# A DLRM tower with two CIN layers on eight cores: gathers in step with the products, a slot that begins with three products, the second tile stored and fetched, and three more split jobs early on

## The chip, the cores and the metric

The kernel runs on the 8 cores of one Trainium2 chip. Every core does the same program on its own 256 of the 2048 rows of the batch, and the cores exchange nothing. The time is that of the slowest core, in microseconds (us) on the device, as the median of several runs. PE is TensorE, DVE is VectorE, ACT is ScalarE, POOL is GpSimd, SP is the engine that here only issues DMAs. Cores 0 to 3 are one die and cores 4 to 7 the other.

## The reference, cut to what matters

```python
e = stack([tbl_f[ids[:, f]] for f in range(39)], axis=1)     # (2048, 39, 16), fp32, from tables in HBM

def _cin_layer(h, h0, W, b):
    z = einsum('bhd,bmd->bhmd', h, h0)                       # every pair of a row of h and a row of h0
    z = z.reshape(z.shape[0], -1, z.shape[-1])
    return relu(einsum('oc,bcd->bod', W, z) + b)             # 128 outputs

y0 = _cin_layer(e, e, W0, b0)                                # 39*39 pairs
next_hidden, direct0 = y0[:, :64, :], y0[:, 64:, :]
direct1 = _cin_layer(next_hidden, e, W1, b1)                 # 64*39 pairs
z = sum(concatenate([direct0, direct1], axis=1), axis=-1)    # (2048, 192)
h = concatenate([z, dense_ctx], axis=1)                      # 208 features
y = relu(relu(h @ W_top1 + b_top1) @ W_top2 + b_top2) @ W_top3
```

## The kernel before, in words

A core's 256 rows are cut into nine tiles: 16 rows, seven times 32 rows, 16 rows. A tile of 32 rows is 512 columns (rows times 16 dimensions), one of 16 rows 256. A tile u goes this way:

- **Gather.** POOL fetches its 39 (padded to 40) features from the tables by indirect DMAs of 128 rows each, into `xg`: 5 for tile 0 and tile 8, 10 for the others.
- **Store, fetch, load.** SP stores `xg` as `feature_rows` in HBM (line L392), fetches it back turned, features on partitions, as `xf` (L398), and loads it replicated, 32 partitions for each feature, as `xm` (L408: four DMAs of 640 KB, two buffers). For tiles 0 and 1, `turn` writes `xf` straight from `xg`, one small DMA for each gather (L382), without the way through HBM.
- **x.** ACT rounds `xf` into the high part of `xt` (`x_high`, L490), and DVE or POOL adds the low part (`x_low`, L365).
- **q jobs (layer 0).** PE broadcasts sums of two features into PSUM (`broadcast`, L697), ACT squares them (L503) into `z`, and PE multiplies by the weights into `y0p` (`weigh`). A square of a sum stands for the product of a pair. There are four q jobs a tile, q0 to q3, the last one small.
- **Hidden rows.** ACT adds the bias and cuts at zero (`layer0_out`, L517 and L518), DVE makes the low part (`y_low`, L611), PE replicates the 64 hidden rows over partitions into `y2` in two halves (`spread`, L706).
- **p jobs (layer 1).** DVE multiplies `xm` by `y2` (`product`, L604) into `z`, PE weighs it into `y1p`. There are ten p jobs a tile, p0 to p9; p0 to p4 use the first half of `y2`, p5 to p9 the second.

A job is weighed in one of two ways. A **whole** one takes two fp32 matmuls (four records at L725). A **split** one takes six fp32r matmuls on a high part `zh` (ACT, L506 or L569) and a low part `zl` (L359 on DVE or POOL, `split_low`): L735, L736, L742.

The work goes in slots t = 0 to 8. In slot t the p jobs of tile t, the q jobs of tile t+1 and the x of tile t+2 are done, in an order that the list `ORDER` writes out, the same for every engine. PE weighs a job `LAG` = 5 jobs after it was due in that list (3 in slot 0), `z` has nine buffers, so a product waits until the job nine before it is weighed, and DVE takes a job's low part two jobs later. In its round `TOP_LOAD_AT` = 3, which ends with the load of tile 2 before and of tile 3 now, SP also loads the weights of the dense layers, 1 MB.

```python
GATHER_AHEAD = 3
GATHERS_AT = (0, 0, 1, 1, 2, 3, 4, 5, 6, 7)      # after which product each gather of a slot stands
Y0_AT = ORDER.index(LAST_Q) + LAG + 1            # where ACT takes layer0_out
```

In the kernel before, POOL gathers tiles 0, 1 and 2 at once (25 gathers), and then the gathers of tile t+3 in slot t, two after product p0, two after p1, and so on to p7.

Of the kernel before, what the change touches and what calls it, by code (L numbers as in the profile page):

```python
# [58 lines left out]

ORDER = [("q", 0), ("q", 1), ("p", 0), ("p", 1), ("q", 2), ("p", 2), ("q", 3), ("p", 3), ("p", 4),  # L60
         ("x", 0), ("p", 5), ("p", 6), ("p", 7), ("p", 8), ("p", 9)]

AHEAD = [("p", 0), ("p", 1), ("p", 2)]
ORDER_FIRST = AHEAD + [job for job in ORDER if job not in AHEAD]
LAST_Q = ("q", NQ // 2)
# [4 lines left out]

GATHER_AHEAD = 3
GATHERS_AT = (0, 0, 1, 1, 2, 3, 4, 5, 6, 7)
POOL_FROM = 2
POOL_LOW = POOL_LATE = [("p", 3), ("p", 7)]
POOL_LAST = [("p", 1), ("p", 4), ("p", 7)]
X_POOL = 6


WHOLE_HEAD = [("q", 0), ("q", 1), ("q", 2)]
WHOLE_EARLY = [job for job in ORDER if job != LAST_Q]  # L80
WHOLE = WHOLE_LATE = [("q", 0), ("q", 2), ("p", 0), ("p", 1), ("p", 2), ("p", 4), ("p", 6), ("p", 8)]
WHOLE_LAST = [("p", 0), ("p", 2)]
LAG = 5
# [5 lines left out]
NX = 3  # L89
TURNED = 2  # L90
W1_HALVES = (slice(0, NP1 // 2), slice(NP1 // 2, NP1))
TURN_AT = (4,)
Y_LOW_AT = 13
Y_SPREAD_AT = (2, 5)
TOP_LOAD_AT = 3
Y0_AT = ORDER.index(LAST_Q) + LAG + 1
Y1_AT = 5
X_LOW_AT = ORDER.index(("x", 0)) + 3

# [19 lines left out]

def order(t):  # L120
    return ORDER_FIRST if t == 0 else ORDER


def load_parts(u):
    return ((0, 2), (2, NG1)) if u == 0 else ((0, 4), (4, NG1)) if u == 1 else ((0, NG1),)

# [12 lines left out]

ZJ = [(t, job) for t in range(-1, NT) for job in order(t) if job[0] != "x" and tile_of(t, job) is not None]  # L140
HEAD = [tj for tj in ZJ if tj[0] < 0]
# [11 lines left out]

def by_slot(t, early, first, late, last):
    return early if t < POOL_FROM else first if t < NT - GATHER_AHEAD else late if t < NT - 1 else last


def whole(t, job):
    return job in (WHOLE_HEAD if t < 0 else by_slot(t, WHOLE_EARLY, WHOLE, WHOLE_LATE, WHOLE_LAST))


def on_pool(t, job):
    return job in by_slot(t, [], POOL_LOW, POOL_LATE, POOL_LAST) and not whole(t, job)

# [53 lines left out]
def dlrm_cin_tower(nc, table, idx_d, qa_d, qb_d, w1_d, sel_d, pairs_d, b0_d, b1_d,  # L218
                   t1_d, bt1_d, t2_d, bt2_d, t3_d, dense_d, xtile, out):
    with ExitStack() as ctx:  # L220
# [148 lines left out]
        def _(sp):  # L369
# [25 lines left out]
            def fetch(u):  # L395

                sp.wait_ge(s_xt, u - 1)
# [3 lines left out]
            def load(u, chosen=(0, 1)):  # L401

                if u >= 2:
                    sp.wait_ge(s_prod, N_PROD[u - 2, LAST_P])
                for part, (g0, g1) in enumerate(load_parts(u)):
                    for m in range(XG) if part in chosen else ():
# [12 lines left out]
            load(1, (0,))  # L419
            for u in range(2, NT):  # L420
                store(u)
                sp.wait_ge(s_store[u % 2], 16 * (u // 2 + 1))
                fetch(u)
                load(u - 1, (1,) if u == 2 else (0, 1))
                if u == TOP_LOAD_AT:
                    sp.wait_ge(s_zero, 2)
                    sp.dma_start(htb[0:DENSE, :], dense_d).then_inc(s_top, 16)
                    sp.dma_start(t1s[:, :, :], t1_d).then_inc(s_top, 16)
                    sp.dma_start(t2s[:, :, :], t2_d).then_inc(s_top, 16)
                    sp.dma_start(t3s[:, :], t3_d).then_inc(s_top, 16)  # L430
                    sp.dma_start(bt1s[:, :], bt1_d).then_inc(s_top, 16)
                    sp.dma_start(bt2s[:, :], bt2_d).then_inc(s_top, 16)
            load(NT - 1)
            for part, columns in enumerate((slice(0, EARLY), slice(EARLY, B))):
# [5 lines left out]
        def _(pool):  # L440
# [9 lines left out]
            pool.wait_ge(s_index, 1)  # L450
            for u in range(GATHER_AHEAD):
                for g in range(NG[u]):
                    gather(u, g)

            done = 0
            for t in range(NT):
                for n, job in enumerate(order(t)):
                    if job[0] == "p" and t + GATHER_AHEAD < NT and job[1] in GATHERS_AT:

                        pool.wait_ge(s_prod, N_PROD[t, job])  # L460
                        for g in range(NG[t + GATHER_AHEAD]):
                            if GATHERS_AT[g] == job[1]:
                                gather(t + GATHER_AHEAD, g)
                    if n == X_LOW_AT and X_POOL <= t + 2 < NT:

                        pool.wait_ge(s_lo_p, done)
                        x_low(pool, t + 2)
                        pool.wait_ge(s_xt, t + 3)
                    if tile_of(t, job) is not None and on_pool(t, job):
                        split_low(pool, t, job, s_lo_p)  # L470
                        done = N_LO_P[t, job]

# [7 lines left out]
        def _(act):  # L480
# [80 lines left out]
            for t in range(NT):  # L561
                for n, job in enumerate(order(t)):
                    u = tile_of(t, job)
# [27 lines left out]
        def _(dve):  # L591
# [57 lines left out]
            for t in range(NT):  # L649
                for n, job in enumerate(order(t)):  # L650
                    if job[0] != "x" and tile_of(t, job) is not None:
                        if job[0] == "p":
                            product(t, job)
                        if t == n == 0:
# [33 lines left out]
        def _(pe):  # L688
# [199 lines left out]
```

## Time and profile before

| | |
|---|---|
| time before, median of 3 runs | 251.35 us (249.18 to 253.56) |
| the profiled execution's own time | 249.67 us |
| its span, slowest core (core 2) | 247.9 us |
| spans of the eight cores | 239.6 to 247.9 us |
| busy share of the span, PE / DVE / POOL / ACT | 85% / 63% / 49% / 39% |
| DMA moved by the core | 26.89 MB, mean 108 GB/s |

The span runs from a core's first instruction to its last one; the profiled execution's own time is 1.8 us more than the longest span. "Idle before, releaser" in a timeline row says how long the engine waited ahead of that instruction and what ended the wait. "Remote" or "another core or an unknown queue" is a signal for which the profile has no sender.

### The profile page before, as it was taken

Reading aid. Unit: us, or ns where it says so; the run is one execution under the profiler, and the core shown is the slowest. Engines: PE = TensorE matmul, PEld = TensorE weight load, DVE = VectorE, ACT = ScalarE, POOL = GpSimd, SP = SyncE. Lnnn points to the kernel's source line nnn. Section 1 sums busy time; section 2 is a strip of 40 time slices with the busy share of each in tenths; the row PEclk is TensorE's granted clock in tenths of the full one; section 3 lists DMA queues with packets and bytes.
Section 4 is the critical chain, followed back from the end, with each engine's and each line's share of the span. In section 5 each row is a group of like instructions: output and inputs, shape, how many; then the busy total and the mean of one; then the engine's idle time right before and its main releaser. Section 6 shows DMA issues by size and latency. Waiting matters only on the chain.

```text
span 247.9 us, 2161 instructions; the slowest of 8 cores (239.6 to 247.9 us)
## 1 busy us (share of the span) xinstructions
PE 211.0 (85%) x720; PEld 132.6 (54%) x720; DVE 156.4 (63%) x168; ACT 96.5 (39%) x134; POOL 121.0 (49%) x103
## 2 busy tenths in 40 slices
PE   0228116569999999999999999999999999998996
PEld 0217105336744545566466646655665566566985
DVE  2133207034795398789967886886698669957802
ACT  2127021052522425345635635364535344424612
POOL 3778775504385067817883888478004301603300
PEclk9999755759999999999999999999999999999999
DMA  6484746671389958953694589289859995000000
GB/s 126 115 230 102 132 89 115 108 169 18 45 118 189 262 55 117 209 101 51 147 207 67 61 199 189 39 73 195 159 57 109 198 186 96 3 0 0 0 0 4
DMA packets 29546, 26.89 MB, mean 108 GB/s; under 512 B 15292, under 2 KB 19444, under 8 KB 29534
## 3 DMA queue, kind: packets, MB, share of 16 engines
q1 hardware_dynamic: 26542, 24.64, 54.6%
q0 software_dynamic: 2560, 0.66, 3.8%
q10 hardware_dynamic: 432, 1.45, 1.8%
q8 instruction: 6, 0.10, 0.2%
q14 instruction: 6, 0.05, 0.1%
HBM read 25.96 MB, written 0.66 MB: 107 GB/s over the span
## 4 chain that ended last, share of the span: by engine, by line
PE 75%; another core or an unknown queue 9%; ACT 4%; DVE 4%; DMA 3%; issue 2%; POOL 1%; SPq 1%; ACTq 0%
PE y1p L725 32%; PE y0p L725 12%; PE y1p L742 5%; PE y1p L735 5%; PE y1p L736 5%; PE bb L697 5%; DMA qb<-in_qb 3%; DVE z L604 2%; ACT z L503 2%; PE y L706 1%; PE y0p L763 1%; PE bb L777 1%; ACT ph L541 1%; PE y0p L735 1%
## 5 line engine op out<-in xcount | busy, mean ns | idle before, releaser
L443 POOL DMA_INDIRECT xg<-in_table,idx x80 | 83.2, 1040 | 60.7 <-DVE z L604 41.9
L604 DVE TENSOR_TENSOR z<-xm,y 128x1024 f32<-128x1024 f32 (+1 forms) x90 | 95.7, 1098 | 15.3 <-PE y L706 11.1
L725 PE MATMUL y1p<-z,w1s 128*128 128x512 f32 (+1 forms) x232 | 98.5, 557 | 0.7 <-ACT r L524 0.7
L725 PEld LDWEIGHTS y1p<-z,w1s 128*128 128x128 f32 x232 | 44.9, 195 | 35.6 <-issue 30.4
L359 POOL TENSOR_TENSOR zl<-z,zh 128x1024 fp32r<-128x1024 f32 (+1 forms) x15 | 33.0, 2200 | 45.8 <-ACT zh L569 45.5
L503 ACT ACTIVATE z<-bb 128x1024 f32<-128x1024 f32 (+2 forms) x35 | 28.5, 838 | 51.0 <-PE bb L697 37.1
L569 ACT ACTIVATE zh<-z 128x1024 fp32r<-128x1024 f32 (+1 forms) x32 | 30.3, 951 | 35.1 <-DVE z L604 35.1
L697 PE MATMUL bb<-xt,sel 103*128 103x512 f32 (+1 forms) x61 | 29.3, 558 | 13.7 <-DVE xt L365 8.4
L725 PE MATMUL y0p<-z,qw 128*128 128x512 f32 (+1 forms) x84 | 38.1, 589 | 0.0
L359 DVE TENSOR_TENSOR zl<-z,zh 128x1024 fp32r<-128x1024 f32 (+1 forms) x23 | 26.0, 1132 | 6.2 <-ACT zh L569 6.2
L725 PEld LDWEIGHTS y0p<-z,qw 128*128 128x128 f32 x84 | 18.0, 216 | 15.1 <-issue 12.6
L697 PEld LDWEIGHTS bb<-xt,sel 103*128 103x128 f32 x61 | 12.6, 215 | 24.0 <-issue 17.2
L735 PE MATMUL y1p<-zh,ph 128*128 128x512 f32 (+1 forms) x64 | 24.5, 389 | 0.0
L611 DVE TENSOR_TENSOR yhl<-r,yhl 64x512 fp32r<-64x512 f32 (+1 forms) x9 | 9.0, 999 | 24.1 <-ACT r L518 19.0
L736 PE MATMUL y1p<-zh,pl 128*128 128x512 f32 (+1 forms) x64 | 23.1, 366 | 0.0
L706 PE MATMUL y<-yhl,sel 128*128 128x512 f32 (+1 forms) x18 | 10.3, 582 | 9.8 <-issue 9.8
L517 ACT ACTIVATE yhl<-y0p,bias 64x512 fp32r<-64x512 f32 (+1 forms) x9 | 5.7, 636 | 33.0 <-PE y0p L732 16.1
L742 PE MATMUL y1p<-zl,ph 128*128 128x512 f32 (+1 forms) x64 | 18.4, 369 | 0.0
L356 DVE TENSOR_TENSOR zh<-z,zh 32x512 fp32r<-32x512 f32 (+1 forms) x9 | 5.6, 624 | 17.4 <-ACT zh L506 14.2
L735 PEld LDWEIGHTS y1p<-zh,ph 128*128 128x128 f32 x64 | 12.0, 188 | 5.2 <-issue 3.3
L736 PEld LDWEIGHTS y1p<-zh,pl 128*128 128x128 f32 x64 | 12.1, 189 | 2.4 <-issue 0.5
L742 PEld LDWEIGHTS y1p<-zl,ph 128*128 128x128 f32 x64 | 11.5, 188 | 2.1
(63 smaller groups left out, 127.7 us busy)
## 6 DMA issues: line engine op xcount, KB each, us to landing
xm<-feature_rows SPq DMA_DIRECT2D x24, 640.0 KB, 15.7
xm<-feature_rows SPq DMA_DIRECT2D x8, 256.0 KB
xm<-feature_rows SPq DMA_DIRECT2D x4, 384.0 KB
xg<-in_table,idx POOLq DMA_INDIRECT x80
w1s<-in_w ACTq DMA_DIRECT2D x2, 640.0 KB
xm<-feature_rows SPq DMA_DIRECT2D x4, 320.0 KB, 6.7
feature_rows<-xg SPq DMA_DIRECT2D x7, 80.0 KB
t1s<-in_t SPq DMA_DIRECT2D x1, 512.0 KB
```

The source lines that it names most:

```text
L359: engine.tensor_tensor(zl[to], z[at], zh[to].bitcast(F32), ALU.subtract).then_inc(s_lo, 1)
L443: pool.indirect_dma_start(xg[:, k, :], None, table, bass.IndirectOffsetOnAxis(idx[:, k:k + 1], 0))\
L503: last = act.activation(z[at], added, ACT.Square)
L569: act.activation(zh[split_used((t, job))], z[used((t, job))], ACT.Copy).then_inc(s_hi, 1)
L604: dve.tensor_tensor(z[at], xm[:, t % 2, 2 * j:2 * j + 2, c], y2[:, v, c].unsqueeze(1).to_broadcast([P, 2, cols(t)]), ALU.mult).then_inc(s_ ...
L611: dve.tensor_tensor(yhl[direct, c], r0[hidden, c], yhl[hidden, c].bitcast(F32), ALU.subtract)\
L697: mm = pe.matmul(sums(t, job)[:, j, 0:cols(u)], sel[0:KX, c * P:(c + 1) * P], xt[:, u % NX, 0:cols(u)], start=True, stop=True)
L706: pe.matmul(y2[:, v, 0:cols(u)], sel[:, (NQ + v) * P:(NQ + v + 1) * P], yhl[:, 0:cols(u)], start=True, stop=True).then_inc(s_y2, 1)
L725: mm = pe.matmul(y[:, c0], (qw if job[0] == "q" else w1s)[r, c, :], z[r, k, k0, c0], start=(c == 0), stop=(job[0] == "p" and c == NP1 - 1))
L735: pe.matmul(y[:, c0], wh[r, c, :], zh[r, ks, k0, c0], start=(c == 0), stop=False)
L736: pe.matmul(y[:, c0], wl[r, c, :], zh[r, ks, k0, c0], start=False, stop=False)
L742: mm = pe.matmul(y[:, c0], wh[r, c, :], zl[r, ks, k0, c0], start=False, stop=(job[0] == "p" and c == NP1 - 1))
```

## The change

`ORDER` now begins with three products, and the x job is last. The special order of slot 0 is gone. POOL gathers only tiles 0 and 1 at once (15 gathers). The remaining 65 gathers follow in one row, ten in slot 0 and twelve in each of the next ones until none is left, each after the product that `GATHERS_AT` names: tile 2 in slot 0, tile 3 and two gathers of tile 4 in slot 1, eight of tile 4 and four of tile 5 in slot 2, and so on. Only tile 0 is turned straight from `xg`; tile 1 is stored and fetched like the others, and its `xm` load is one piece. SP now issues store, fetch and load of the same tile in a row, where it had issued the load of the tile before. In slots 0 and 1 the jobs q1, q2 and p5 are split, with DVE taking their low parts; from slot 2 on q2 is split where p9 was. `x_low` of the tiles 6 to 8 is on DVE and not on POOL, `x_low(1)` stands after p2, and `layer0_out` stands after the last job of the slot.

```diff
-ORDER = [("q", 0), ("q", 1), ("p", 0), ("p", 1), ("q", 2), ("p", 2), ("q", 3), ("p", 3), ("p", 4),
-         ("x", 0), ("p", 5), ("p", 6), ("p", 7), ("p", 8), ("p", 9)]
-
-AHEAD = [("p", 0), ("p", 1), ("p", 2)]
-ORDER_FIRST = AHEAD + [job for job in ORDER if job not in AHEAD]
+ORDER = [("p", 0), ("p", 1), ("p", 2), ("q", 0), ("q", 1), ("p", 3), ("q", 2), ("p", 4), ("q", 3),
+         ("p", 5), ("p", 6), ("p", 7), ("p", 8), ("p", 9), ("x", 0)]
...
-GATHER_AHEAD = 3
-GATHERS_AT = (0, 0, 1, 1, 2, 3, 4, 5, 6, 7)
+FIRST_GATHERED = 2
+GATHERS_PER_SLOT = (10,) + (12,) * (NT - 1)
+GATHERS_AT = {10: (0, 0, 1, 2, 3, 4, 4, 5, 6, 7), 12: (0, 1, 2, 2, 3, 4, 5, 5, 6, 7, 8, 9)}
 POOL_FROM = 2
-POOL_LOW = POOL_LATE = [("p", 3), ("p", 7)]
+POOL_LOW = [("p", 3), ("p", 7)]
 POOL_LAST = [("p", 1), ("p", 4), ("p", 7)]
-X_POOL = 6
...
-WHOLE_EARLY = [job for job in ORDER if job != LAST_Q]
-WHOLE = WHOLE_LATE = [("q", 0), ("q", 2), ("p", 0), ("p", 1), ("p", 2), ("p", 4), ("p", 6), ("p", 8)]
+WHOLE_EARLY = [job for job in ORDER if job not in (("q", 1), ("q", 2), LAST_Q, ("p", 5))]
+WHOLE = [("q", 0), ("p", 0), ("p", 1), ("p", 2), ("p", 4), ("p", 6), ("p", 8), ("p", 9)]
 WHOLE_LAST = [("p", 0), ("p", 2)]
...
-TURNED = 2
+TURNED = 1
 W1_HALVES = (slice(0, NP1 // 2), slice(NP1 // 2, NP1))
-TURN_AT = (4,)
...
-Y0_AT = ORDER.index(LAST_Q) + LAG + 1
+Y0_AT = ORDER.index(LAST_Q) + LAG
 Y1_AT = 5
-X_LOW_AT = ORDER.index(("x", 0)) + 3
+X_LOW_AT = ORDER.index(("x", 0))
+X_SECOND_AT = 2
...
 def load_parts(u):
-    return ((0, 2), (2, NG1)) if u == 0 else ((0, 4), (4, NG1)) if u == 1 else ((0, NG1),)
+    return ((0, 2), (2, NG1)) if u == 0 else ((0, NG1),)
...
             turn(0, range(NG[0]))
             store(0)
-            turn(1, range(TURN_AT[0]))
             sp.wait_ge(s_store[0], 16)
             load(0)
-            turn(1, range(TURN_AT[0], NG[1]))
-            store(1)
-            sp.wait_ge(s_store[1], 16)
-            load(1, (0,))
-            for u in range(2, NT):
+            for u in range(1, NT):
                 store(u)
                 sp.wait_ge(s_store[u % 2], 16 * (u // 2 + 1))
                 fetch(u)
-                load(u - 1, (1,) if u == 2 else (0, 1))
+                load(u)
...
-            for u in range(GATHER_AHEAD):
+            for u in range(FIRST_GATHERED):
                 for g in range(NG[u]):
                     gather(u, g)
 
-            done = 0
+            paced = [(u, g) for u in range(FIRST_GATHERED, NT) for g in range(NG[u])]
             for t in range(NT):
-                for n, job in enumerate(order(t)):
-                    if job[0] == "p" and t + GATHER_AHEAD < NT and job[1] in GATHERS_AT:
+                now = paced[:GATHERS_PER_SLOT[t]]
+                paced = paced[GATHERS_PER_SLOT[t]:]
+                for n, job in enumerate(ORDER):
+                    if job[0] == "p" and now:
 
                         pool.wait_ge(s_prod, N_PROD[t, job])
-                        for g in range(NG[t + GATHER_AHEAD]):
-                            if GATHERS_AT[g] == job[1]:
-                                gather(t + GATHER_AHEAD, g)
+                        for ug, at in zip(now, GATHERS_AT[GATHERS_PER_SLOT[t]]):
+                            if at == job[1]:
+                                gather(*ug)
```

How the program stands on the engines, at three places.

**POOL, its first gathers, before.** The rows are gathers (`xg`); a row with `s_prod` waits for a product of DVE.

```order
L443 DMA xg<-in_table,idx 128x16 [waits s_index]
L443 DMA xg<-in_table,idx 128x16 x24
L443 DMA xg<-in_table,idx 128x16 [waits s_prod]
L443 DMA xg<-in_table,idx 128x16
L443 DMA xg<-in_table,idx 128x16 [waits s_prod]
```

**POOL, the same place, now.**

```order
L431 DMA xg<-in_table,idx 128x16 [waits s_index]
L431 DMA xg<-in_table,idx 128x16 x14
L431 DMA xg<-in_table,idx 128x16 [waits s_prod]
L431 DMA xg<-in_table,idx 128x16
L431 DMA xg<-in_table,idx 128x16 [waits s_prod] x4
```

The ten gathers of tile 2 stood among the 24 that wait for nothing, and stand now behind the products p0 to p7 of slot 0.

**SP, tiles 2 and 3, before.** `feature_rows<-xg` is a store, `xf<-feature_rows` a fetch, `xm<-feature_rows` a load.

```order
L392 DMA feature_rows<-xg 128x10x16 [waits s_gather2]
L398 DMA xf<-feature_rows 39x512 [waits s_xt,s_store0]
L408 DMA xm<-feature_rows 32x6x512 x4
L392 DMA feature_rows<-xg 128x10x16 [waits s_gather3]
L398 DMA xf<-feature_rows 39x512 [waits s_xt,s_store1]
```

**SP, the same place, now.**

```order
L385 DMA feature_rows<-xg 128x10x16 [waits s_gather2]
L392 DMA xf<-feature_rows 39x512 [waits s_xt,s_store0]
L402 DMA xm<-feature_rows 32x10x512 [waits s_prod]
L402 DMA xm<-feature_rows 32x10x512 x3
L385 DMA feature_rows<-xg 128x10x16 [waits s_gather3]
L392 DMA xf<-feature_rows 39x512 [waits s_xt,s_store1]
```

The load between the two stores was the rest of tile 1's, and is now tile 2's, so that the fetch of tile 3 stands behind the load of tile 2.

**PE, the end of slot 0, before.** The last weighings of slot 0 (256 columns) and the first broadcasts of slot 1 (`bb<-xt`, tile 2).

```order
L732 MATMUL y0p<-zh,qh 128x512 [waits s_lo_v,s_hi]
L725 MATMUL y1p<-z,w1s 128x256 [waits s_prod]
...
L725 MATMUL y1p<-z,w1s 128x256
L697 MATMUL bb<-xt,sel 128x512 [waits s_xt,s_hi]
L697 MATMUL bb<-xt,sel 128x512
L697 MATMUL bb<-xt,sel 128x512 [waits s_hi]
L697 MATMUL bb<-xt,sel 128x512
L706 MATMUL y2<-yhl,sel 128x512 [waits s_prod,s_ylo]
```

**PE, the same place, now.**

```order
L716 MATMUL y0p<-zh,qh 128x512 [waits s_lo_v,s_hi]
L719 MATMUL y1p<-zh,ph 128x256 [waits s_hi]
...
L709 MATMUL y1p<-z,w1s 128x256
L690 MATMUL y2<-yhl,sel 128x512 [waits s_prod,s_ylo]
L709 MATMUL y1p<-z,w1s 128x256 [waits s_prod]
L709 MATMUL y1p<-z,w1s 128x256
L681 MATMUL bb<-xt,sel 128x512 [waits s_xt,s_hi]
L681 MATMUL bb<-xt,sel 128x512
```

Four whole p jobs stood between q3 (L732) and the first broadcast of slot 1. Now p5 (split), p6, the spread and p7 stand there.

## Rows read from the trace of the kernel before

**Rows 1.** The page, part 1: busy time, share of span, instructions.

```profile
PE 211.0 (85%) x720; PEld 132.6 (54%) x720; DVE 156.4 (63%) x168; ACT 96.5 (39%) x134; POOL 121.0 (49%) x103
```

**Rows 2.** Span and mean granted clock of core 6.

```profile
core 6: 245.3 us, clock 0.963
```

**Rows 3.** The chain that ended last, core 2: start, length (us), what.

```profile
62.87 0.93 PE bb L697 x4
...
93.93 0.23 PE y0p L735
...
95.33 3.43 PE y1p L725 x8
...
118.38 3.43 PE y1p L725 x8
```

**Rows 4.** Timeline of ACT, core 2: start, busy (us), line, idle before.

```profile
34.31 0.47 ACT L517 ACTIVATE yhl<-y0p,bias 64x256 fp32r<-64x256 f32 x1 [9.73 <-remote]
...
42.76 1.02 ACT L503 ACTIVATE z<-bb 128x1024 f32<-128x1024 f32 x1 [7.10 <-remote]
50.51 2.50 ACT L503 ACTIVATE z<-bb 128x1024 f32<-128x1024 f32 x3 [6.73 <-remote]
...
53.38 0.62 ACT L490 ACTIVATE xt<-xf 39x512 fp32r<-39x512 f32 x1
```

**Rows 5.** Timeline of DVE, core 2.

```profile
37.89 0.69 DVE L604 TENSOR_TENSOR z<-xm,y 128x512 f32<-128x512 f32 x1 [2.29 <-issue]
...
88.54 1.22 DVE L359 TENSOR_TENSOR zl<-z,zh 128x1024 fp32r<-128x1024 f32 x1
```

**Rows 6.** Timeline of POOL, core 2: last gathers of tiles 2, 3, 4.

```profile
36.23 0.95 POOL L443 DMA_INDIRECT xg<-in_table,idx  x1 [0.30 <-issue]
...
57.97 0.95 POOL L443 DMA_INDIRECT xg<-in_table,idx  x1 [0.30 <-issue]
...
77.71 0.94 POOL L443 DMA_INDIRECT xg<-in_table,idx  x1 [0.30 <-issue]
```

**Rows 7.** Timeline of SP's DMA issues, core 2.

```profile
41.86 0.38 SPq L392 DMA_DIRECT2D feature_rows<-xg  x1
44.20 0.32 SPq L398 DMA_DIRECT2D xf<-feature_rows  x1
...
60.35 0.38 SPq L392 DMA_DIRECT2D feature_rows<-xg  x1
63.59 0.31 SPq L398 DMA_DIRECT2D xf<-feature_rows  x1
63.95 4.93 SPq L408 DMA_DIRECT2D xm<-feature_rows  x4
...
86.15 0.38 SPq L392 DMA_DIRECT2D feature_rows<-xg  x1
89.25 0.33 SPq L398 DMA_DIRECT2D xf<-feature_rows  x1
```

**Rows 8.** Timeline of PE, core 6, around its longest late wait.

```profile
88.02 1.22 PE L742 MATMUL y0p<-zl,qh 128*128 128x512 f32 x2 [4.28 <-DVE zl L359]
89.04 6.16 PE L725 MATMUL y1p<-z,w1s 128*128 128x512 f32 x8
```

**Rows 9.** Window, core 6: PE, PEld, DVE, ACT, POOL busy; granted clock; DMA share; GB/s.

```profile
88.00:95.00 7.00, 6.98 (x10) 3.25 (x11) 6.94 (x8) 2.74 (x3) 5.76 (x6) 0.56 0.64 98
```

**Rows 10.** Timeline of DVE, core 6: the product that waits for tile 2's load.

```profile
84.48 2.35 DVE L604 TENSOR_TENSOR z<-xm,y 128x1024 f32<-128x1024 f32 x2 [13.54 <-DMA xm<-feature_rows]
```

**Rows 11.** SP's issues, core 6: fetch of tile 2, store and fetch of tile 4.

```profile
45.53 0.32 SPq L398 DMA_DIRECT2D xf<-feature_rows  x1
...
78.07 0.38 SPq L392 DMA_DIRECT2D feature_rows<-xg  x1
88.20 0.33 SPq L398 DMA_DIRECT2D xf<-feature_rows  x1
```

**Rows 12.** Timeline of ACT, core 6: `x_high` of tile 2.

```profile
49.55 0.63 ACT L490 ACTIVATE xt<-xf 39x512 fp32r<-39x512 f32 x1 [6.84 <-DMA xf<-feature_rows]
```

More of the change, by code:

```diff
@@ L117, in chunks @@
     return [NQ - 1] if job == LAST_Q else [2 * n, 2 * n + 1]
-def order(t):
-    return ORDER_FIRST if t == 0 else ORDER
 def load_parts(u):
-    return ((0, 2), (2, NG1)) if u == 0 else ((0, 4), (4, NG1)) if u == 1 else ((0, NG1),)
+    return ((0, 2), (2, NG1)) if u == 0 else ((0, NG1),)
 def parts(job):
@@ L136, in tile_of @@
     return u if 0 <= u < NT else None
-ZJ = [(t, job) for t in range(-1, NT) for job in order(t) if job[0] != "x" and tile_of(t, job) is not None]
+ZJ = [(t, job) for t in range(-1, NT) for job in ORDER if job[0] != "x" and tile_of(t, job) is not None]
 HEAD = [tj for tj in ZJ if tj[0] < 0]
@@ L151, in count_upto, with by_slot @@
     return out
-def by_slot(t, early, first, late, last):
-    return early if t < POOL_FROM else first if t < NT - GATHER_AHEAD else late if t < NT - 1 else last
+def by_slot(t, early, middle, last):
+    return early if t < POOL_FROM else middle if t < NT - 1 else last
 def whole(t, job):
-    return job in (WHOLE_HEAD if t < 0 else by_slot(t, WHOLE_EARLY, WHOLE, WHOLE_LATE, WHOLE_LAST))
+    return job in (WHOLE_HEAD if t < 0 else by_slot(t, WHOLE_EARLY, WHOLE, WHOLE_LAST))
 def on_pool(t, job):
-    return job in by_slot(t, [], POOL_LOW, POOL_LATE, POOL_LAST) and not whole(t, job)
+    return job in by_slot(t, [], POOL_LOW, POOL_LAST) and not whole(t, job)
 def has_low(t, job):
@@ L395, in fetch, with load @@
             def fetch(u):
-                sp.wait_ge(s_xt, u - 1)
+                if u >= 2:
+                    sp.wait_ge(s_xt, u - 1)
                 sp.dma_start(xf[:, u % 2, 0:cols(u)], rows(u).rearrange("(f s) d -> f (s d)", f=FPAD)[0:F, :])\
                   .then_inc(s_xf[u % 2], 16)
-            def load(u, chosen=(0, 1)):
+            def load(u):
                 if u >= 2:
@@ L405, in load @@
                 for part, (g0, g1) in enumerate(load_parts(u)):
-                    for m in range(XG) if part in chosen else ():
+                    for m in range(XG):
                         one = rows(u).rearrange("(g m s) d -> m g (s d)", g=NG1, m=XG)[m:m + 1, g0:g1, :]
@@ L432, in _ @@
                     sp.dma_start(bt2s[:, :], bt2_d).then_inc(s_top, 16)
-            load(NT - 1)
             for part, columns in enumerate((slice(0, EARLY), slice(EARLY, B))):
@@ L450, in _ @@
             pool.wait_ge(s_index, 1)
-            for u in range(GATHER_AHEAD):
+            for u in range(FIRST_GATHERED):
                 for g in range(NG[u]):
                     gather(u, g)
-            done = 0
+            paced = [(u, g) for u in range(FIRST_GATHERED, NT) for g in range(NG[u])]
             for t in range(NT):
-                for n, job in enumerate(order(t)):
-                    if job[0] == "p" and t + GATHER_AHEAD < NT and job[1] in GATHERS_AT:
+                now = paced[:GATHERS_PER_SLOT[t]]
+                paced = paced[GATHERS_PER_SLOT[t]:]
+                for n, job in enumerate(ORDER):
+                    if job[0] == "p" and now:
                         pool.wait_ge(s_prod, N_PROD[t, job])
-                        for g in range(NG[t + GATHER_AHEAD]):
-                            if GATHERS_AT[g] == job[1]:
-                                gather(t + GATHER_AHEAD, g)
[L464 to L468, printed above, removed]
+                        for ug, at in zip(now, GATHERS_AT[GATHERS_PER_SLOT[t]]):
+                            if at == job[1]:
+                                gather(*ug)
                     if tile_of(t, job) is not None and on_pool(t, job):
                         split_low(pool, t, job, s_lo_p)
-                        done = N_LO_P[t, job]
             for u in range(TURNED):
@@ L561, in _ @@
             for t in range(NT):
-                for n, job in enumerate(order(t)):
+                for n, job in enumerate(ORDER):
                     u = tile_of(t, job)
@@ L649, in _ @@
             for t in range(NT):
-                for n, job in enumerate(order(t)):
+                for n, job in enumerate(ORDER):
                     if job[0] != "x" and tile_of(t, job) is not None:
@@ L653, in _ @@
                             product(t, job)
-                        if t == n == 0:
+                        if t == 0 and n == X_SECOND_AT:
                             x_low(dve, 1)
@@ L659, in _ @@
                             split_low(dve, *ZJ[i], s_lo_v)
-                    if n == X_LOW_AT and t + 2 < min(NT, X_POOL):
-                        x_low(dve, t + 2)
                     if n == Y_LOW_AT and t + 1 < NT:
                         y_low(t + 1)
+                    if n == X_LOW_AT and t + 2 < NT:
+                        x_low(dve, t + 2)
                     if n == Y1_AT + 2 and t >= 1:
@@ L791, in _ @@
                 if i < len(ZJ):
-                    t, n = ZJ[i][0], order(ZJ[i][0]).index(ZJ[i][1])
+                    t, n = ZJ[i][0], ORDER.index(ZJ[i][1])
                     for v in range(NV):
```

## The prediction

> **What bounds the kernel now.** I read first the page's busy part: PE is busy for 211.0 of 247.9 us, far ahead of the others [rows 1]. Then the chain that ended last: from 62.87 us, where PE broadcasts q0 of tile 2, it stays on PE almost to the end, and the same two p jobs stand at 95.33 and at 118.38 us, so a slot is 23.05 us of PE work with nothing between [rows 3]. Past the first slots only two things count: how much PE has to weigh, and when it may begin. The beginning is where time lies idle. I measure it by one mark, the first broadcast of slot 1 (q0 of tile 2), at 62.87 us on core 2, the slowest [rows 3].
>
> Three waits lie ahead of that mark on core 2: ACT waits 9.73, 7.10 and 6.73 us for signals without a sender in the profile [rows 4]. The third row is the square of q1. Because of them x of tile 2 is not late there: its `x_high` runs at 53.38, well before the mark [rows 4]. Core 6 is different: its `x_high` of tile 2 waits 6.84 us for the fetch, until 49.55 [rows 12]. It later loses 4.28 us of PE, because the load of tile 2 keeps DVE waiting for 13.54 us [rows 8, 10]. So x of tile 2 is the next thing to be late, and how the change treats it decides.
>
> **Term 1: tile 2's gathers behind the products of slot 0.** Before, the last of them is issued at 36.23 and ends at 37.18, its data is there for the store at 41.86, and the fetch follows at 44.20 [rows 6, 7]. Now the last one stands behind product p7. I follow core 2, keeping the late signals of rows 4. Product p0 starts at 37.89 as before [rows 5]; p1, p2 and `x_low(1)` at 0.7 us each put the first broadcast of slot 0 1.4 us later, and I move the two late squares with it, so q1's square starts at 51.9. It takes 1.0 us and, as q1 is now split, its rounded copy 1.0 more: 53.9. DVE then makes the low part (1.22 [rows 5]) until 55.1, and only then p4 (55.8), since DVE works in order. Behind p4 stand two gathers, 1.25 us each with the gap of 0.30 [rows 6]. The next split, q2, has its copy at 55.9 and its low part at 57.1; p5 ends at 57.8, p6 at 58.5, the part of q3 at 59.2, p7 at 59.9. POOL trails: two gathers to 58.3, then p5's, p6's and p7's to 62.1.
>
> From the last gather to the store it was 1.4 us with little else on the DMAs (58.92 to 60.35) [rows 6, 7]: 63.5. From store to fetch it was 2.3 and 3.2 us [rows 7]: 66.2. From fetch to `x_high` it was 4.0 us on core 6 with a load under way [rows 11, 12]; I take 2.5, near the store's 2.3, because tile 1's load was issued some 30 us earlier: 68.7. `x_high` and `x_low` are 0.6 and 0.7: the mark comes at 70.0, **7.1 us later** than 62.87. PE is through with p7 by about 63.7 and stands idle for 6.3 us. Of the delay, p7 (0.86 at 256 columns) and the spread (0.23) are then already done, which stood behind the mark before: net **+6.0**. Ends: +4, if the gather, store and fetch take their shortest rows and the products run closer; +10, if the gathers land as late as those of tile 4, 7.5 us after issue (78.65 to 86.15 [rows 6, 7]).
>
> **Term 2: fewer fp32 jobs.** A whole job is 1.72 us (half of 3.43), a split one 1.40 (93.93 to 95.33) [rows 3]. Three jobs more are split in slots 0 and 1. Slot 0's lie before the mark and are in term 1; slot 1's three give 3 x 0.32: **-1.0**. From slot 2 on q2 takes the place of p9: nothing. DVE's share (63% [rows 1]) leaves room for three low parts a slot, and for the `x_low` that POOL did.
>
> **Term 3: the clock.** On core 6, right after an idle stretch of 4.28 us, two p jobs took 6.16 us where they usually take 3.43 [rows 3, 8]; the granted clock of the stretch was 0.56 of full, mostly its lower level of 1.2 GHz in place of 2.4 [rows 9]. That is 2.7 us for one such idle stretch. The new wait of 6.3 us should cost the same: **+2.7**, with 0 and 3.5 as ends. The Trainium skill (TensorE: Matmul & The Clock Gate, Part 1: The HAM clock gate) says that the ramp after idleness costs under 1% of a usual kernel's span. One ramp would be an estimate of at most 2.5 us by that, and the sum 0.2 us less; the row is above it, and I keep the row.
>
> **Term 4: tiles 3 and 4.** Now SP issues the load of tile 2 right behind its fetch, at about 66.5. Tile 3's gathers are paced by slot 1's products up to p7; by the same reckoning as above p7 is made some 12.5 us after the mark, and POOL ends at 84.5. But before, the gathers that ran beside a load were there only at 86.15, 22.2 us after the load of 63.95 [rows 7]. So tile 3's are there at 86 to 88.7, its x after store, fetch, high and low part (2.7 + 2.3 + 1.3) at 92.3 to 95.0. PE wants it at 70.0 + 22.1 + 2.7 = 94.8: nothing lost, barely. Then SP issues load 3 and the dense weights, at 89 to 91.7. A store behind them waits for them: before, from 63.95 to the fetch at 89.25 it was 25.3 us [rows 7], and on core 6 the store of 78.07 was done only at 88.20 [rows 11]. So the fetch of tile 4 is issued at 114.3 to 117.0, its x is ready 3.6 us later, at 117.9 to 120.6, and PE wants it at 95.0 + 23.05 = 118.0. Lost: 0 to 2.6, I take **+1.3**. From tile 5 on the gathers end earlier in their slot, and with no dense weights in the queue a load and a store take less than the 23.05 us of a slot: no more waits.
>
> The wait of tile 3's gathers for the load rests on one row. By the Trainium skill (DMA: Bandwidth & Descriptors, Queues, rings and completion order) each DMA engine takes turns between the queues it has work for, packet by packet, so that POOL's gathers should slip in between the packets of SP's load. By that tile 3 would land about 1.4 us after issue and term 4 would be 0, the sum 1.3 us less. The 7.5 us of rows 6 and 7 speak against it here.
>
> **Rest.** The hidden rows of the next tile now come out two jobs before PE wants them, 1.40 + 1.72 = 3.1 us, and ACT and DVE need 0.7 + 0.7 + 0.7 with their signals, 2.2: covered by 0.9 us. Should the cover go, it costs up to 1 us in each of seven slots. Tile 1's x comes by store and fetch instead of six small issues: on core 2 it is not waited for; nothing.
>
> **Sum, on core 2:** 6.0 - 1.0 + 2.7 + 1.3 = +9.0 us. On the profiled execution's own time of 249.67: **258.7 us**. The median of the three runs is 251.35, 1.7 above that execution, so against it the forecast is +2.9%. I keep the number. A difference within 2% (246.3 to 256.4) can't be told from no change.
>
> **Rivals.**
> *A, not slower: the late signals go.* Core 6 [rows 2], on the other die, has none of these waits. If they come from what the DMA queues do in that stretch (the ten small turns of tile 1 go, the load of tile 0 starts earlier), the change may remove them, and cores like core 6 decide. There I reckon term 1 at +4.5 (x of tile 2 at about 55.5 instead of 51.0, since the gathers of slot 0 end near 45 and wait for tile 1's load) less 1.1, terms 2 to 4 at +3.0, and back come the 4.28 us of rows 8 with their 2.7 of slow clock, because tile 2's load is now issued ahead of tile 3's store and without the dense weights: 4.5 - 1.1 + 3.0 - 7.0 = -0.6. That is 245.3 - 0.6 + 1.8 = 246.5 us. It decides once rows 4's waits shrink by over 9 us together. For it: they are on one die only, in one stretch. Against: no row shows what sends them.
> *B, the waits add up.* x is late for tiles 2, 3 and 4, each time by more than 3 us, and each idle stretch brings its slow clock: 10 - 1.1 - 1.0 + 3 + 3 + 3 x 2.7 = 17, so 266.7 us. For it: the ends of terms 1 and 4, and 13.54 us in rows 10 for a load with the dense weights behind it.
> *C, the gathers are hidden.* The products run ahead of PE further than I have them, x of tile 2 is there when PE has done p7, and only the spare work moves: about +1, 251 us.
> *D, faster by over 2%:* A, and term 1 hidden as well: 242 us.
>
> **How the numbers follow.** Chances: forecast 0.50 (its own range 254 to 264), A 0.17, B 0.15, C 0.10, D 0.08. Of the forecast's part about a tenth of the whole lies below 256.4, where the terms come out at their low ends. So slower by over 2%: 0.40 + 0.15 plus a little of A and C where other terms run high, 0.58; within 2%: 0.32; faster: 0.10. The range leaves out D and the top of B: 246 to 267 us.
>
> **What would show it.** In the profile after: the last gather of tile 2 behind p7, `x_high` of tile 2 right at the end of its fetch, PE idle for about 6 us before the first broadcast of slot 1 on every core; the mark at 68 to 72 on the die with the late signals, near 56 on the other; two or three jobs behind it at the lower level of the granted clock; the product that waited for tile 2's load on core 6 waiting no more; the fetch of tile 4 issued only after the dense weights. Slots from 4 on at 23.05 us. I would be wrong if PE had no wait before that mark, if the late signals were gone, or if a wait stood in every slot.

## The result, and the profile after

The changed kernel takes **272.12 us** (median of 4 runs, 270.78 to 280.98) where the kernel before, run beside it, takes 250.26: the ratio is 1.087, with a 95% interval of 1.077 to 1.098. The forecast was 258.7 us with a range of 246 to 267. The direction was right, and the size was wrong by more than its range. In some runs of a kernel the cores of one die were held at a lower clock (here the one of 280.98 us), so below I give the time of its other runs, called "undisturbed", and the ratios rest on these alone.

Page of the profile after, part 1, and two of its groups of instructions: busy time and mean, then idle time with its releaser. It answers to [rows 1].

```profile
PE 215.4 (80%) x732; PEld 135.5 (50%) x732; DVE 160.5 (59%) x177; ACT 101.0 (37%) x140; POOL 112.4 (42%) x100
...
L709 PE MATMUL y1p<-z,w1s 128*128 128x512 f32 (+1 forms) x248 | 112.8, 586 | 10.3 <-ACT r L508 10.3
...
L681 PE MATMUL bb<-xt,sel 103*128 103x512 f32 (+1 forms) x61 | 31.5, 594 | 30.4 <-DVE xt L358 30.4
```

This is core 4, the slowest now. PE has only 4.4 us more to do than core 2 had, but two waits stand ahead of it: 30.4 us for x (6.7 of them ahead of the very first broadcast, where this core had waited 5.6 us before), and 10.3 us for ACT's read of `y1p` (L508, the sum of a tile's p jobs). Before, every core had one such wait, of 0.7 us.

Spans of the cores after.

```profile
core 1: 268.5 us, clock 0.919
core 2: 255.5 us, clock 0.951
...
core 4: 270.8 us, clock 0.921
```

The slowest core is another one. To see where it loses, I read one mark in each tile, the second spread of hidden rows, on the same core before and after (us, before / after):

| | tile 1 | tile 2 | tile 3 | tile 4 | tile 7 | span |
|---|---|---|---|---|---|---|
| core 2 | 66.7 / 62.5 | 91.2 / 86.9 | 114.6 / 111.9 | 137.7 / 136.9 | 206.6 / 211.3 | 247.9 / 255.5 |
| core 4 | 52.5 / 67.9 | 76.9 / 96.8 | 105.4 / 126.9 | 128.4 / 151.8 | 197.3 / 226.2 | 239.6 / 270.8 |

Core 4 is 15.4 us late at tile 1, gets to 21.5 by tile 3, and from there both cores lose the same 1.8 to 1.9 us in each slot. Core 2 is 4.2 us *early* at tile 1, and is still slower in the end.

**The wait in every slot.** PE of core 4 at the turn from tile 3 to tile 4 (the start of slot 4): start, busy, what, idle before.

```profile
150.46 1.88 PE L709 MATMUL y1p<-z,w1s 128*128 128x512 f32 x4
151.78 0.80 PE L690 MATMUL y<-yhl,sel 128*128 128x512 f32 x1
154.18 1.98 PE L709 MATMUL y1p<-z,w1s 128*128 128x512 f32 x4 [1.59 <-ACT r L508]
```

ACT of core 4 in the same stretch.

```profile
150.66 1.02 ACT L487 ACTIVATE z<-bb 128x1024 f32<-128x1024 f32 x1 [1.16 <-PE bb L681]
151.58 1.02 ACT L490 ACTIVATE zh<-bb 128x1024 fp32r<-128x1024 f32 x1
152.49 1.06 ACT L553 ACTIVATE zh<-z 128x1024 fp32r<-128x1024 f32 x1
153.43 0.69 ACT L508 ACTIVATE r<-y1p,bias 128x512 f32<-128x512 f32 x1
```

The job at 150.46 is p9, the last into the sum of tile 3; the job at 154.18 is p0 of the next tile, which starts the sum anew in the same place. ACT must read it between the two. PE is through with p9 at about 151.8, but ACT first squares and rounds q1 and rounds p3, and reads at 153.43 to 154.1. Before, q0 and q1 (`y0p`) stood between p9 and p0 on PE: 3.4 us of other work at 1.72 us a whole job, and no wait but one of 0.7 us.

**The waits for x.** The chain that ended last, core 4: start, length, what.

```profile
22.97 7.66 DMA xg<-in_table,idx
30.65 2.71 DMA feature_rows<-xg
33.38 3.10 DMA xf<-feature_rows
...
51.86 4.07 DMA xg<-in_table,idx
55.95 2.33 DMA feature_rows<-xg
58.29 3.36 DMA xf<-feature_rows
61.67 0.64 ACT xt L474
62.33 0.70 DVE xt L358
63.17 1.19 PE bb L681 x2
...
107.57 4.05 DMA xg<-in_table,idx
111.64 3.84 DMA feature_rows<-xg
115.50 4.19 DMA xf<-feature_rows
```

PE of core 4, the first broadcasts of slots 0, 1, 2 and 3 (lines left out between).

```profile
38.00 1.19 PE L681 MATMUL bb<-xt,sel 103*128 103x512 f32 x2 [9.98 <-DVE xt L358]
...
63.17 1.19 PE L681 MATMUL bb<-xt,sel 103*128 103x512 f32 x2 [8.02 <-DVE xt L358]
...
91.12 0.81 PE L681 MATMUL bb<-xt,sel 103*128 103x512 f32 x2 [2.44 <-DVE xt L358]
...
121.20 0.70 PE L681 MATMUL bb<-xt,sel 103*128 103x512 f32 x2 [3.21 <-DVE xt L358]
```

The chain is a loop: a product releases a gather, this the store, the fetch, x, the broadcast, its square, and so the next products. The waits ahead of slots 0 and 1 stand on every core (6.4 to 10.0 and 5.9 to 8.9 us); those ahead of slots 2 and 3 on cores 1, 3, 4, 7 (2.4 to 5.4 us) and 1, 3, 4, 5 (1.2 to 3.2 us). Cores 0, 2 and 6 have neither, and are through at 255 to 257 us.

**What went away.** In the profile after, no core waits between 25 and 70 us for a signal without a sender as in [rows 4], and on core 6 no product waits for a load any more, where the one of [rows 10] had waited 13.54 us.

### The profile page after: what moved, and what is told of

Same layout as the page of the kernel before. It is cut to its first block, busy times and chain, and to the rows that moved or that the text cites. A ratio compares the mean times of both kernels' runs of the same rounds, so it can differ in the third digit from the quotient of the medians.

```text
span 270.8 us, 2168 instructions; the slowest of 8 cores (255.5 to 270.8 us)
## 1 busy us (share of the span) xinstructions
PE 215.4 (80%) x732; PEld 135.5 (50%) x732; DVE 160.5 (59%) x177; ACT 101.0 (37%) x140; POOL 112.4 (42%) x100
## 4 chain that ended last, share of the span: by engine, by line
PE 54%; DMA 18%; POOL 9%; ACT 8%; issue 7%; DVE 3%; ACTq 0%
PE y1p L709 27%; POOL xg L431 8%; DMA xg<-in_table,idx 7%; DMA xf<-feature_rows 6%; PE bb L681 5%; DMA feature_rows<-xg 4%; PE y1p L719 3%; PE y1p L726 3%; PE y1p L720 3%; PE y0p L709 3%; ACT zh L490 3%; ACT zh L553 2%; ACT r L508 2%; PE y0p L719 2%; PE y0p L726 2%
## 5 line engine op out<-in xcount | busy, mean ns | idle before, releaser
L709 PE MATMUL y1p<-z,w1s 128*128 128x512 f32 (+1 forms) x248 | 112.8, 586 | 10.3 <-ACT r L508 10.3
L681 PE MATMUL bb<-xt,sel 103*128 103x512 f32 (+1 forms) x61 | 31.5, 594 | 30.4 <-DVE xt L358 30.4
L352 DVE TENSOR_TENSOR zl<-z,zh 128x1024 fp32r<-128x1024 f32 (+1 forms) x29 | 32.3, 1118 | 36.1 <-ACT zh L490 35.5
L358 DVE TENSOR_TENSOR xt<-xf,xt 39x512 fp32r<-39x512 f32 (+1 forms) x9 | 5.6, 626 | 25.3 <-ACT xt L474 25.1
L490 ACT ACTIVATE zh<-bb 128x1024 fp32r<-128x1024 f32 (+2 forms) x25 | 20.4, 815 | 0.0
L719 PE MATMUL y1p<-zh,ph 128*128 128x512 f32 (+2 forms) x56 | 20.3, 370 | 0.0
L720 PE MATMUL y1p<-zh,pl 128*128 128x512 f32 (+2 forms) x56 | 19.7, 359 | 0.0
L709 PE MATMUL y0p<-z,qw 128*128 128x512 f32 (+1 forms) x44 | 17.7, 533 | 0.0
L719 PE MATMUL y0p<-zh,qh 128*128 128x512 f32 (+1 forms) x32 | 15.7, 494 | 0.0
L726 PE MATMUL y1p<-zl,ph 128*128 128x512 f32 (+2 forms) x56 | 15.6, 360 | 0.0
L719 PEld LDWEIGHTS y1p<-zh,ph 128*128 128x128 f32 (+1 forms) x56 | 10.6, 189 | 4.7 <-issue 3.5
```

The costliest lines, as they stand in the source:

```text
L352: engine.tensor_tensor(zl[to], z[at], zh[to].bitcast(F32), ALU.subtract).then_inc(s_lo, 1)
L490: last = act.activation(zh[split_used((t, job))], added, ACT.Square)
L681: mm = pe.matmul(sums(t, job)[:, j, 0:cols(u)], sel[0:KX, c * P:(c + 1) * P], xt[:, u % NX, 0:cols(u)], start=True, stop=True)
L709: mm = pe.matmul(y[:, c0], (qw if job[0] == "q" else w1s)[r, c, :], z[r, k, k0, c0], start=(c == 0), stop=(job[0] == "p" and c == NP1 - 1))
L719: pe.matmul(y[:, c0], wh[r, c, :], zh[r, ks, k0, c0], start=(c == 0), stop=False)
L720: pe.matmul(y[:, c0], wl[r, c, :], zh[r, ks, k0, c0], start=False, stop=False)
```

## The experiments

Eleven kernels, on four chips, each beside the kernel before on its own chip (undisturbed medians of 249.7 to 252.0 us). A difference of 1 or 2 us between kernels on different chips is therefore no evidence.

**1. The changed kernel, ACT reads the sum one job earlier.**

```diff
-Y1_AT = 5
+Y1_AT = 4
```

> The changed kernel with one number changed: ACT reads y1p (layer 1's output of the tile before) after the squares of q1 and ahead of the rounded copy of p3, where it stood behind that copy. Theory R (the turn of y1p: p0 is now weighed right behind p9 of the tile before, in the one bank that ACT still has to read): the wait of 1.59 us ahead of p0 shrinks by the 0.94 us between the starts of that copy and the read, to about 0.6, so slots from 3 on take 24.0 us in place of 24.95, and the time falls by 5 to 6 us. Rival G (only the pace of the gathers matters): the gathers' loop is not touched, no change beyond 1 us.

Undisturbed 266.9 and 267.6 us, 4.5 to 5.2 less than 272.1. The kernel before took 251.3 to 252.1 us on this chip and 249.1 to 251.4 beside the changed kernel, so the gain may be up to 2 us more. Core 4's waits:

```profile
PE bb L681 <- DVE xt L358: 32.9, 5, 10.3
PE y1p L709 <- ACT r L508: 5.2, 8, 0.7
```

The read comes 0.94 us earlier, the wait is 0.65 in place of 1.59, and the slot 24.0 in place of 24.95 us. So the length of the wait is set by what ACT has queued ahead of the read. The waits for x stay.

**2. The changed kernel with the gathers ahead, as before.**

```diff
-            for u in range(FIRST_GATHERED):
+            for u in range(3):
...
-                now = paced[:GATHERS_PER_SLOT[t]]
+                now = [(t + 3, g) for g in range(NG[t + 3])] if t + 3 < NT else []
```

> The changed kernel with the old pace of gathers: tiles 0 to 2 at once, then tile t+3 in slot t. Theory G (the loop of product, gather, store, fetch, x, square, product makes x of tiles 2, 3 and 4 late): the wait before the first broadcast of slot 1 goes from 6 to 9 us to 1 or less, those for x of tiles 3 and 4 go, and the slowest core gains 13 us (6 to 8 of the first, 5 of the others, 1 to 2 of clock). Theory R alone: the waits of 1.59 us stay, and little else moves. Rival D (the order of SP's DMAs makes x late, not the gathers): less than 4 us gained.

Undisturbed 260.7 and 263.0 us: 9 to 11 less. Core 4's waits:

```profile
PE bb L679 <- DVE xt L358: 21.6, 3, 8.8
...
PE y1p L707 <- ACT r L506: 10.8, 8, 1.6
```

The waits for x of tile 3 are gone, those for x of tile 4 are gone but for 0.5 and 0.6 us on cores 6 and 3, and slots stay at 24.95 us. The three left on core 4 are ahead of the head (the q jobs of tile 0) and of slots 0 and 1. Ahead of slot 1 PE still waits 5.42 us (2.6 to 5.4 on cores 4 to 7, at most 0.2 on the others), though tile 2's gathers are issued by 38 us. The chain of core 4 says why:

```profile
37.03 11.57 DMA xg<-in_table,idx
48.60 0.02 issue
48.62 6.41 DMA feature_rows<-xg
55.02 0.02 issue
55.04 3.58 DMA xf<-feature_rows
```

SP issues tile 1's whole load from 34.03 on, ahead of this store; beside it the last gathers land 11.57 us after issue and the store takes 6.41, which took 2.48 before (41.57 to 44.05 us on core 4). Before, only the first 1 MB of that load stood ahead of the store. So the pacing is one cause of the wait at the mark, and the likely other is the load of tile 1, issued whole (2.5 MB) ahead of tile 2's store; no run moved that load back, so this second cause is argued and not shown. Waits without a sender are back on cores 0 to 3, the longest of 14.9 us on core 1.

**3 and 4. The kernel before with the order alone, and with the pacing alone.** Number 3 has the new `ORDER`, `Y0_AT` and `X_LOW_AT`; number 4 the 15, 10, 12, 12 gathers.

> The kernel before with the new order of jobs alone (three products first, x last, layer 0's output after the last job). Theory R: every slot from 2 on takes 24.95 us in place of 23.05, six to seven slots, so 12 to 13 us slower than the kernel before, with no wait for x. Theory G: 0 to 2 us slower. If the new order's other margins (hidden rows, x) mattered, there would be waits at the spread of each slot too, which the changed kernel has not.

> The kernel before with the new pace of gathers alone (15 at once, ten in slot 0, then twelve a slot), SP's order as before. Theory G: the loop through products and gathers is there in the old order too: the first broadcast of slot 1 waits, x of tile 3 perhaps too, 5 to 10 us slower. In the old order x is wanted three jobs earlier in the slot, so the waits may even be longer than in the changed kernel, up to 15 us. Rival D: within 3 us of the kernel before.

The order alone: undisturbed 270.7 to 272.8 us, ratio 1.079 (1.068 to 1.090). The pacing alone: 309.91 us, 1.229 (1.219 to 1.238). Waits of the order alone on core 3, and two slots of it with PE's busy time first, the granted clock third from the end:

```profile
PE y1p L725 <- ACT r L524: 14.8, 8, 3.7
```

```profile
113.50:140.40 26.90, 24.99 (x74) 14.24 (x73) 18.47 (x19) 11.44 (x14) 15.59 (x12) 0.94 0.59 107
194.30:219.50 25.20, 23.29 (x74) 13.48 (x73) 17.76 (x18) 11.22 (x14) 6.16 (x4) 1.00 0.56 109
```

The order alone is nearly as slow as the whole change, mostly by one wait: 1.92 us a slot. (On cores 4 to 7 the one ahead of slot 2 is 5.9 to 8.4 us, as p3, which ACT rounds ahead of the read, is late: on core 6 its product had waited 8.61 us for a load.) That is 0.33 more than in the changed kernel, which fits that p9 is split here (1.40 against 1.72 us), so that PE is through sooner and ACT no earlier. Some slots take 25.2 us and others 26.9 with PE busy 1.7 us longer at a clock of 0.94: I had expected 12 to 13 us slower, and these drops, 1.7 us in each of four slots of core 3, can make most of the rest. The pacing alone is far worse than my 5 to 15 us. Core 7:

```profile
ACT xt L494 <- DMA xf<-feature_rows: 71.6, 6, 18.4
PE bb L701 <- DVE xt L366: 53.0, 6, 14.8
DVE z L608 <- DMA xm<-feature_rows: 39.7, 5, 16.0
```

In the old order x is wanted earlier in the slot (its low part stands ahead of p8, and q0 ahead of p0), and PE of core 7 waits 5.5, 7.5, 14.8, 11.0 and 3.9 us for x of tiles 2 to 6. So the two edits don't add: beside the pacing the new order, with SP's order and the rest of the change, takes some 38 us off, and the price of the order is the turn of `y1p`.

**5 and 6. The order alone, with q0 put back between p9 and p0.** In number 6 the x job is at its old place too.

```diff
-ORDER = [("p", 0), ("p", 1), ("p", 2), ("q", 0), ("q", 1), ...
+ORDER = [("q", 0), ("p", 0), ("p", 1), ("p", 2), ("q", 1), ...
```

> The kernel before with the order of the changed one, except that q0 stands ahead of the three products in every slot from 1 on (slot 0 as in the kernel before). So the weighing of q0 stands on PE between p9 of one tile and p0 of the next. Against the order alone (271.75 us) one job is moved. Theory (the sum y1p has one place in PSUM, and ACT must have read it before p0 may start it anew): q0 takes 1.72 us whole, the wait of 1.92 us per slot shrinks to 0.2 at most, slots go back to 23.0 to 23.3 us, time 250 to 254 us. Rival (three products side by side cost for another reason: ACT's or DVE's order, or the clock): the slots stay at 24.5 us or more, time 262 us or more.

> As the order with one q job between, but the x job stands at its old place behind q3 (x_low three places later), so that the broadcast of q0, now first in the slot, need not wait for it. The turn theory: ahead of p0 the wait is 0.2 us as with one q between, the waits of 3.4 to 3.6 us ahead of q0's broadcast are gone, slots are 23.2 us, time 251 to 255 us: 17 to 20 us off the order alone, by one job moved and x kept early. Rival (what made one q between so slow was more than x, such as the clock or the three products in a row): slots over 24.5 us, time 262 us or more.

Number 5: 287.75 us undisturbed. By its time alone that is the rival's "262 us or more", and far above both kernels that it lies between. PE of core 7:

```profile
147.94 1.19 PE L697 MATMUL bb<-xt,sel 103*128 103x512 f32 x2 [3.59 <-DVE xt L365]
160.96 1.55 PE L725 MATMUL y1p<-z,w1s 128*128 128x512 f32 x3 [0.24 <-ACT r L524]
```

The wait at the turn fell to 0.24 us as the theory said, but my edit made another: with the x job last and q0 first, the broadcast follows right behind x's low part, and waits 2.7 to 3.6 us in seven slots (its mean granted clock is 0.889). Number 6 takes this second wait away: undisturbed 255.3 to 256.8 us, 1.022 (1.013 to 1.032) times before, some 16 us less than the order alone. Core 2:

```profile
PE y1p L725 <- ACT r L524: 6.1, 6, 1.9
```

Ahead of p0 it waits 0.25 to 0.81 us in four slots and 1.76 and 1.89 in two, more than the 0.2 expected, and the 5 to 6 us over before agree with that. On cores 4 to 7 one wait of 4.5 to 8.3 us is left (on core 4 ahead of slot 2, behind a product that waits 10.16 us for its load). One job between the two, with x early, undoes nearly three quarters of the loss (7.9% against 2.2%).

**7. Both repairs of the changed kernel together.** The edits of 1 and 2.

> The changed kernel with both single repairs: 25 gathers at once and tile t+3 in slot t as before, and ACT's read of the sum one job earlier. If the two causes are apart (waits for x in slots 1 to 3; the read of y1p in every slot), slots are 24.0 us without waits for x(3) and x(4), and the gains add: 272.1 less about 11 and about 6 gives 254 to 257 us. Rival (the causes overlap: the x chain was only hidden or shown by the longer slot): the second repair brings under 3 us on top of the first, 258 us or more.

258.16 us, 1.033 (1.014 to 1.051) times before: 14.0 off the changed kernel, where 1 and 2 gave 4.5 to 5.2 and 9 to 11 alone. The time is above the 254 to 257 that I gave and on the edge of the rival's (258 or more), and the second repair brings 2.5 to 4.8 us on top of the first; with the chips' own differences, whether the two add up in full is not decided. The slots do show the repair of the turn whole: they are 24.0 us, and x(4) is waited for on core 7 alone (1.1 us). Slots are still 0.95 us above the 23.05 of before, by the 0.65 that is left at the turn and 0.3 around it.

**8. The kernel before with the early splits alone.**

```diff
-WHOLE_EARLY = [job for job in ORDER if job != LAST_Q]
+WHOLE_EARLY = [job for job in ORDER if job not in (("q", 1), ("q", 2), LAST_Q, ("p", 5))]
```

> The kernel before with only q1, q2 and p5 of slots 0 and 1 split. The prediction's term 2: slot 1's three give 3 x 0.32 us, so 1.0 us faster, 251.3 for 252.3 us. Rival (the rounded copies and low parts in slot 0 come late behind ACT's late squares, and put off the products): 0 to 2 us slower, with a longer wait ahead of the first broadcast of slot 1.

Undisturbed 249.29 and 250.09 us, before 248.56 to 252.15: no difference to be seen. The forecast of 1.0 us less is neither shown nor excluded; the splits don't cost 2 us.

**9 to 11. The late signals.** The kernel before with 15 gathers at once; tile 2's ten behind p0 of slot 0 (9); tile 3's ten behind p7 of slot 0 as well (10); tile 4's behind p3 to p7 of slot 1 as well (11).

> The kernel before, but only the 15 gathers of tiles 0 and 1 are issued at once, and the ten of tile 2 all behind product p0 of slot 0, ahead of tile 3's; all else as before. Theory (the late signals of 7 to 17 us go with the number of gathers issued at once): no wait of over 6 us without a sender on any core of the first die, spread of slot 0 at 26 to 30 us on all cores as in the changed kernel; x of tile 2 then comes at about 50 us, the mark near 56 on all cores, and the time is 246 to 250 us. Rival (they went with something else of the change, such as the small turns of tile 1): waits of over 6 us remain on at least one core of the first die, and the time is 251 to 256 us.

> The kernel before with 15 gathers at once, the ten of tile 2 behind product p0 of slot 0 and the ten of tile 3 behind p7 of slot 0; from slot 1 on as before. So no row of gathers is longer than 15, where with fifteen at once the second row still had 20. Theory (the late signals stand at the end of a long unbroken row of gathers: at 31 to 45 us with 25 at once, at 47 to 65 us with 20 in the second row, none with at most 15): no wait of over 4 us without a sender on any core, mark at 55 to 58 us, 246 to 250 us. Rival (they come by die and chip, whatever the gathers): waits of over 5 us on two or more cores of one die, time 251 us or more. If x of tile 3 comes late instead, a wait for it stands ahead of slot 2's first broadcast.

> As the kernel without the long row, but the ten gathers of tile 4 stand behind p3 to p7 of slot 1, so that they don't join tile 3's ten (in the last run they did, into a row of 20 from 47.7 to 72.1 us on core 3, with a wait for a signal without a sender from 66.6 to 77.2 us). Theory (the late signals stand at the end of an unbroken row of about 20 gathers or more): no wait of over 4 us without a sender on any core; time 246 to 250 us on a chip where the kernel before takes 251, unless x of tile 4 comes late. Rival (they come whatever the length of the rows): waits of over 5 us on two or more cores of one die, time 250 to 253 us.

Number 9: 254.45 us undisturbed; waits without a sender of 5 to 9 us on cores 4 to 7, most of them ending at 47 to 64 us and one at 84. Number 10: undisturbed 250.3 to 252.1 us, 1.008 (1.003 to 1.013); the rows of slots 0 and 1 had joined after all, and cores 0, 1 and 3 wait 7.3, 9.0 and 10.6 us until 76.5, 69.4 and 77.2. Number 11: 255.3 and 257.3 us undisturbed, and still this on core 2, ACT first and then two gathers of POOL:

```profile
76.09 0.68 ACT L520 ACTIVATE yhl<-y0p,bias 64x512 fp32r<-64x512 f32 x1 [9.28 <-remote]
```

```profile
47.80 0.94 POOL L444 DMA_INDIRECT xg<-in_table,idx  x1 [6.53 <-DVE z L607]
...
71.84 0.94 POOL L444 DMA_INDIRECT xg<-in_table,idx  x1 [0.31 <-issue]
```

The edit of number 11 did not do everywhere what it was for. On core 2 the gathers from 47.80 to 71.84 us are still one row of 20, with no pause over 0.62 us. On core 3 the row did break, into ten and ten with 2.9 us between, and core 3 has no such wait. So this run doesn't refute the unbroken row as a condition. It isn't enough by itself either: in number 10 cores 4, 5 and 7 have such rows of 20 and no wait. What holds in all the profiles: the kernels that gather 15 at once and then pace (the changed one, 1 and 4) have no such wait, the others have them on cores of one die, in or just behind a stretch in which some 20 or more gathers follow closely, and the waits move with that stretch. What holds the signal back stays open. None of the three is shown to beat the kernel before.

## Why the prediction was wrong, step by step

- **Rest, "the slots": the failed step.** I had slots from 4 on at 23.05 us and priced the new order only by the hidden rows, whose cover of 0.9 us did hold (0.5 us of wait for tile 1's hidden rows, none in slots 4 to 7 of core 4). I looked at `y0p` and not at `y1p`, so the turn of `y1p` stood in the sum at nothing, without a reason. It measured 1.9 us a slot: the wait of 1.59 us, with 0.3 us around it (the spread ahead of it runs out alone, 0.80 in place of 0.63 us, and the four matmuls of p0 take 1.41 in place of 1.31), makes 24.95 us. From tile 4 to the end core 2 loses 8.4 us, and core 4 7.8. Runs 1, 3 and 6 show cause and size. It could have been read ahead: `ORDER` has two q jobs between p9 and p0 before and none after, and two whole jobs are 3.43 us of cover by [rows 3].
- **Term 1.** The mechanism was right: the last gather of tile 2 behind p7, `x_high` at the end of its fetch, PE idle 6.1 us ahead of the mark on core 2 where I had 6.3, and 5.9 to 8.9 us over all cores. But run 2 shows that the gathers' place is not all of it: with them ahead, 5.42 of core 4's 8.02 us remain, behind a slow landing and store beside tile 1's load. The place was wrong: core 2's mark came at 57.6, not 70.0, since the late signals of [rows 4] were gone.
- **Rest, tile 1's x: wrong off core 2.** I had "nothing", reasoned on a core where a late signal covered it. Core 4 waits 9.98 us ahead of slot 0's first broadcast, where it had waited 5.57 before, and all later gathers follow from there. Of the 15.4 us at tile 1 these are 4.4.
- **Term 3.** Right in kind: behind the 8.02 us of idle, the stretch from 63 to 69 us on core 4 had a granted clock of 0.61, and from 91 to 97 us, behind 2.44 us, 0.72. There one p job took 3.49 us (at 91.73), where 1.9 is usual, so that a short wait, too, costs more than its length. It stood once in the sum and happened up to three times.
- **Term 4: too small.** I had x(3) just in time and x(4) 0 to 2.6 us late. Measured, 0 to 5.4 and 0 to 3.2. The reason was wrong too. I had tile 3's gathers landing 7.5 us late behind a load: on core 4 they landed 2.27 us after issue (80.34). I had the fetch of tile 4 waiting for the dense weights: core 4's chain has its last gather issued at 107.57 behind a late product, landing 4.05 us later, and the store goes out in that moment, at 111.64. So x of tile 4 was late by the loop of gathers. Run 2, which leaves the dense weights where they are and moves the gathers ahead, takes nearly all of both waits away.
- **Term 2.** Too small to be seen (run 8).
- **Rivals.** A's half came true (no late signals, the wait of [rows 10] gone), but without the gain: the cores of the other die lost what core 2 got. B's terms are added up wrongly: 10 - 1.1 - 1.0 + 3 + 3 + 3 x 2.7 is 22.0 and not 17, so B stood at 271.7 us and not at 266.7. That this is near the measured 272.12 is luck: B makes all of it from late x and has no wait at the turn, and x of all three tiles was late by over 3 us on no core. That what I listed as disproof, "if a wait stood in every slot", had no case, no price and no chance of its own, and that B was added up 5 us too low, is why the range ended at 267.
- I followed the core that was slowest before. Its own span grew by 7.6 us, near my 9.0, but that is luck, two errors that cancel: I had the mark 12.4 us too late, and what follows it some 11 us too short (from the mark to the end core 2 took 185.0 us before and 198 after, where I had 1.9 more). The time is now set by core 4, the fastest before.

## What to carry to other kernels

When an order is changed, list each accumulator that has a single place, and for each the work that stands between its last matmul and its next first one; then look at what its reader has queued ahead of the read. A wait there comes back in every round, while here a late input was paid in two to four slots. Follow the forecast on the fastest core too: an edit that is covered on a disturbed core by its disturbance is bare on the others.

## What was not expected of the hardware

- A wait of 1.59 us costs a slot 1.9 us, and in the order alone waits of 1.92 us cost 2.2 in some slots and 3.9 in others: in the latter the granted clock was 0.94 over the slot and PE busy 1.7 us longer for the same 74 matmuls.
- Gathers of core 4 landed 2.27, 4.05 and 4.07 us after the last issue, 7.66 at the start, and 11.57 beside a load of 2.5 MB, where 1.4 had been the time with little else on the DMAs [rows 6, 7].
- Waits for signals without a sender of up to 16.8 us came and went with how the gathers are spread, on one die at a time, and on either die depending on the chip.
